# First layer of an interaction network: three of its seven product chunks from full-precision passes to passes on high and low parts

**Profiler page.** The page is one execution under the profiler, slowest core; times in us unless marked ns, Lnnn a source line. Parts: engine busy times, 40 slices in busy tenths (PEclk is TensorE's granted clock), DMA queues, the critical chain, the costliest instruction groups (busy, mean ns, idle before and its releaser), DMA issues.

```text
span 673.5 us, 11218 instructions
## 1 busy us (share of the span) xinstructions
PE 642.9 (95%) x2602; PEld 474.0 (70%) x2602; DVE 564.0 (84%) x878; ACT 543.4 (81%) x1909; POOL 406.4 (60%) x474
## 2 busy tenths in 40 slices
PE   3689999999999999999999999999999999998998
PEld 2656777777767677777767776777676777776874
DVE  3438888989898899989798979998898989899890
ACT  2339789989797989889798979897988888899773
POOL 7555896767767575766766667767575434152700
PEclk9799999999999999999999999999999999999999
DMA  8245523333323242322323332323142330110000
GB/s 289 21 75 127 137 27 70 57 75 57 76 50 81 45 83 45 63 67 32 89 32 71 56 75 54 77 51 80 44 79 47 54 73 6 32 54 0 1 0 1
DMA packets 89556, 41.30 MB, mean 61 GB/s; under 512 B 80240, under 2 KB 83312, under 8 KB 87383
## 3 DMA queue, kind: packets, MB, share of 16 engines
q1 hardware_dynamic: 82498, 39.49, 26.7%
q0 software_dynamic: 5120, 1.29, 2.3%
q10 hardware_dynamic: 1904, 0.15, 0.2%
HBM read 36.39 MB, written 1.81 MB: 57 GB/s over the span
## 4 chain that ended last, share of the span: by engine, by line
PE 74%; ACT 15%; DVE 5%; issue 3%; DMA 1%; DVEq 0%; ACTq 0%; SPq 0%; another core or an unknown queue 0%
PE yb L997 16%; PE yb L1001 16%; PE yb L998 16%; PE p L962 13%; ACT yb L666 12%; PE pq L974 5%; DVE x L837 2%; ACT x1h L649 1%; PE yb L1110 1%; PE p L1055 1%; PE p L1087 1%; DVE acc L831 1%; DMA gram<-in_L_rec_W_dram 1%; PE p L1085 1%; PE p L1083 1%
## 5 line engine op out<-in xcount | busy, mean ns | idle before, releaser
L666 ACT ACTIVATE yb<-yb,x0t 128x128 f32<-128x128 f32 x1728 | 465.4, 404 | 79.6 <-PE yb L1001 68.1
L831 DVE TENSOR_TENSOR acc<-acc,yb 128x512 f32<-128x512 f32 (+1 forms) x512 | 324.3, 670 | 45.1 <-ACT yb L666 40.0
L997 PE MATMUL yb<-w1h,x1h 128*128 128x512 f32 (+1 forms) x640 | 304.2, 475 | 6.8 <-DVE acc L831 4.9
L1001 PE MATMUL yb<-w1h,x1l 128*128 128x512 f32 (+1 forms) x640 | 247.5, 387 | 0.0
L998 PE MATMUL yb<-w1l,x1h 128*128 128x512 f32 (+1 forms) x640 | 247.2, 386 | 0.0
L445 POOL DMA_INDIRECT emb<-in_table_dram,idx x160 | 152.6, 954 | 52.5 <-issue 45.7
L997 PEld LDWEIGHTS yb<-w1h,x1h 128*128 128x128 f32 x640 | 120.1, 188 | 69.1 <-DVE acc L831 32.4
L998 PEld LDWEIGHTS yb<-w1l,x1h 128*128 128x128 f32 x640 | 120.5, 188 | 44.8 <-issue 24.7
L492 POOL TENSOR_TENSOR bdiag<-mask,x0t 128x312 f32<-128x312 f32 x64 | 45.6, 713 | 157.2 <-PE pq L974 156.6
L516 POOL TENSOR_TENSOR late<-late,x0r 117x512 f32<-117x512 f32 (+1 forms) x105 | 132.5, 1294 | 9.4 <-DMA late<-x_scratch 9.2
L1001 PEld LDWEIGHTS yb<-w1h,x1l 128*128 128x128 f32 x640 | 120.1, 188 | 24.9 <-DVE x1l L792 0.4
(11 more groups left out here) (108 smaller groups left out, 305.9 us busy)
## 6 DMA issues: line engine op xcount, KB each, us to landing
late<-x_scratch SPq DMA_DIRECT2D x45, 312.0 KB
late<-x_scratch SPq DMA_DIRECT2D x30, 234.0 KB
x0r<-x_scratch SPq DMA_DIRECT2D x15, 234.0 KB
emb<-in_table_dram,idx POOLq DMA_INDIRECT x160
gram<-in_L_rec_W_dram SPq DMA_DIRECT2D x1, 2496.0 KB
late<-x_scratch SPq DMA_DIRECT2D x15, 156.0 KB
x_scratch<-emb SPq DMA_DIRECT2D x75, 20.0 KB
w2t<-in_L_rec_W_dram SPq DMA_DIRECT2D x1, 1280.0 KB
```

Of the source, the lines that this page charges most:

```text
L666: op = act.activation(part, part, ACT.Copy, scale=x0t[u][:, t, j:j + 1])
L831: dve.tensor_tensor(part, part, parts(y_bank(t, m), n), ALU.add).then_inc(summed, 1)
L997: pe.matmul(y[:, 0:w], hi, w1h[:, at:at + w], start=True, stop=False)
L1001: pe.matmul(y[:, 0:w], lo, w1h[:, at:at + w], start=False, stop=True).then_inc(bank_ready, 1)
```

**Old kernel.**

| | before |
| --- | --- |
| time, median of 3 runs | 674.43 us (673.49 to 675.2) |
| the profiled execution's own time | 675.25 us |
| its span in the profile | 673.5 us |
| TensorE matmul busy | 642.9 us (95%) |
| VectorE busy | 564.0 us (84%) |
| ScalarE busy | 543.4 us (81%) |
| GpSimd busy | 406.4 us (60%) |
| chain that ended last | TensorE 74%, ScalarE 15%, VectorE 5%, issue 3% |
| line 962, first-layer matmul, 224 records (two for each chunk) | 114.6 us busy |
| lines 997, 998, 1001, second-layer matmuls, 640 each | 304.2, 247.2 and 247.5 us busy |
| line 516, GpSimd pair products, 105 | 132.5 us busy, mean 1294 ns |
| line 666, ScalarE scales, 1728 | 465.4 us busy, mean 404 ns; idle before them, mostly for line 1001, 79.6 us |

**Computes.**

```python
def _cin_layer(X0, Xi, W, b):
    H = W.shape[0]                       # 128
    Wr = W.reshape(H, F0_, Fi)           # F0_ = 39; Fi = 39 in the first layer, then 128
    return jnp.einsum('hjk,bjd,bkd->bhd', Wr, X0, Xi) + b[None, :, None]
Xi = X0
for W, b in Ws:                          # three layers
    Xi = _cin_layer(X0, Xi, W, b)
    res.append(Xi.sum(axis=2))
z = concatenate(res, axis=1)
h = relu(concatenate([z, dense_ctx], axis=1) @ W_top1 + b_top1)
h = relu(h @ W_top2 + b_top2)
y = h @ W_top3
```

**Change tried.** From group 2 on, chunks 3, 5 and 6 of the first layer no longer multiply `w0t` with `pairs` in full precision. Their weights are split once into high and low parts (`w0h`, `w0l`), ScalarE copies the high part of each of the three products into a float32r tile at the slots (0,3), (1,7) and (1,9), and GpSimd subtracts to give the low part. Chunks 3 and 5 take three passes: high times high, low weights times high, high weights times low. Chunk 6 has 78 rows, so 39 rows are free: two small DMA transfers put the pairs' high rows under the high rows and under the low rows, two others do so once for the weights' low rows, and two passes over 117 rows give the same three products. The other four chunks, and all chunks of groups 0 and 1, stay as they were.

```diff
@@ -94,6 +94,14 @@
 EARLY = 4
+THREE = (3, 5)
+STACKED = CHUNKS - 1
+SPLIT = THREE + (STACKED,)
+ACT_HIGH = {3: (0, 3), 5: (1, 7), 6: (1, 9)}
+FIRST_SPLIT = 2
 PLAIN = 8
 SPLIT_RING = 4
...
@@ -146,8 +154,8 @@
         x2 = [sb(f"x2_{u}", [P, HID]) for u in range(2)]
         bdiag = [sb(f"bdiag{u}", [P, TILE_B, GRAM]) for u in range(2)]
         spare = [sb(f"spare{i}", [P, BATCH], F32R) for i in range(8)]
-        ctx_w = sb("ctx_w", [CTX_ROWS, TOP1], F32R)
-        ctx_x = sb("ctx_x", [CTX_ROWS, BATCH], F32R)
+        ctx_wide = sb("ctx_wide", [P, TOP1], F32R)
+        ctx_tall = sb("ctx_tall", [P, BATCH], F32R)
         gram = sb("gram", [P, GRAM, BATCH])
         z0 = sb("z0", [P, BATCH])
         x1s = sb("x1s", [P, GROUP_B, DIM])
...
@@ -176,6 +184,13 @@
         zl = [spare[7][:, :], w1l[:, z1_at], w1l[:, z2_at]]
         h1 = [gram[:, H1_AT + c, :] for c in range(TOP1 // P)]
         h2 = [gram[:, H2_AT + c, :] for c in range(TOP2 // P)]
+        ctx_w = ctx_wide[0:CTX_ROWS, :]
+        ctx_x = ctx_tall[0:CTX_ROWS, :]
+        w0h = ctx_wide[:, :].rearrange("p (i h) -> p i h", h=HID)
+        w0l = ctx_tall[:, :].rearrange("p (i h) -> p i h", h=HID)
+        pair_h = [spare[2 * i] for i in range(len(SPLIT))]
+        pair_l = [spare[2 * i + 1] for i in range(len(SPLIT))]
+        low_tmp = pair_l[-1]
         shifted = [flat[:, 13312 + i * TILES * ROWS:13312 + (i + 1) * TILES * ROWS].rearrange("p (t r) -> p t r", t=TILES)
                    for i in range(4)]
...
@@ -276,6 +298,18 @@
             return T * N_SUM + SUM_ORDER.index(m) + 1
+        ACT_SPLIT = tuple(c for c in SPLIT if c in ACT_HIGH)
+        POOL_SPLIT = tuple(c for c in SPLIT if c not in ACT_HIGH)
+        def highs(g, c):
+            by = ACT_SPLIT if c in ACT_SPLIT else POOL_SPLIT
+            return (g - FIRST_SPLIT) * len(by) + by.index(c) + 1
+        def lows(g, c):
+            return (g - FIRST_SPLIT) * len(SPLIT) + SPLIT.index(c) + 1
         def at_least(T, n):
             return not isinstance(T, int) or T >= n
...
@@ -354,9 +388,25 @@
                 sp.dma_start(x0r[0:ROWS, :], bass.AP(first.tensor, first.offset, [[0, REPS], [GROUP_N, FIELDS], [1, GROUP_N]])
                              ).then_inc(x0r_in, 16)
+            def stack_pairs(g):
+                i = SPLIT.index(STACKED)
+                sp.wait_ge(pair_low, lows(g, STACKED))
+                sp.dma_start(pair_h[i][LAST_ROWS:ROWS, :].bitcast(F32), pair_h[i][0:FIELDS, :].bitcast(F32)).then_inc(pair_stacked, 16)
+                sp.dma_start(pair_l[i][LAST_ROWS:ROWS, :].bitcast(F32), pair_h[i][FIELDS:LAST_ROWS, :].bitcast(F32)).then_inc(pair_stacked, 16)
+            def stack_weights():
+                i = SPLIT.index(STACKED)
+                sp.wait_ge(w0_low, len(SPLIT))
+                sp.dma_start(w0h[LAST_ROWS:ROWS, i, :].bitcast(F32), low_tmp[0:FIELDS, 0:HID].bitcast(F32)).then_inc(w0_stacked, 16)
+                sp.dma_start(w0l[LAST_ROWS:ROWS, i, :].bitcast(F32), low_tmp[FIELDS:LAST_ROWS, 0:HID].bitcast(F32)).then_inc(w0_stacked, 16)
             def load_rolled(g, u):
                 for h, (c0, c1) in enumerate(((0, EARLY), (EARLY, CHUNKS))):
+                    if h == 1 and at_least(g, FIRST_SPLIT + 1):
+                        stack_pairs(g - 1)
                     sp.wait_ge(l0_done if h == 1 else l0_early, g)
                     for q in range(REPS):
                         n = c1 - c0 - (1 if q == REPS - 1 and c1 == CHUNKS else 0)
...
@@ -516,6 +568,29 @@
                 pool.tensor_tensor(pairs[0:rows, c, :], pairs[0:rows, c, :], x0r[0:rows, :],
                                    ALU.mult).then_inc(pairs_ready, 1)
+            def low_weights():
+                for i, c in enumerate(SPLIT):
+                    rows = ROWS if c < CHUNKS - 1 else LAST_ROWS
+                    dst = w0l[0:rows, i, :] if c != STACKED else low_tmp[0:rows, 0:HID]
+                    pool.wait_ge(w0_high, i + 1)
+                    pool.tensor_tensor(dst, w0t[0:rows, c, :], w0h[0:rows, i, :].bitcast(F32), ALU.subtract).then_inc(w0_low, 1)
+            def low_pairs(g, c):
+                if not at_least(g, FIRST_SPLIT):
+                    return
+                rows = ROWS if c < CHUNKS - 1 else LAST_ROWS
+                h, l = pair_h[SPLIT.index(c)], pair_l[SPLIT.index(c)]
+                if c in ACT_SPLIT:
+                    pool.wait_ge(pair_high, highs(g, c))
+                else:
+                    pool.wait_ge(pairs_ready, g * CHUNKS + c + 1)
+                    pool.tensor_copy(h[0:rows, :], pairs[0:rows, c, :]).then_inc(pair_high_by_pool, 1)
+                    pool.wait_ge(pair_high_by_pool, highs(g, c))
+                pool.tensor_tensor(l[0:rows, :], pairs[0:rows, c, :], h[0:rows, :].bitcast(F32),
+                                   ALU.subtract).then_inc(pair_low, 1)
             def period(g, u, after):
                 todo = list(range(PER_Q)) if after > 2 else []
...
@@ -532,15 +607,24 @@
                         if todo:
                             gather(1 - u, todo.pop(0))
                     if t == 0 and after > 0:
+                        for c in SPLIT:
+                            if c < EARLY:
+                                low_pairs(g + 1, c)
                         for c in range(EARLY, CHUNKS):
                             pair_chunk(g + 1, c)
+                    if t == 1 and after > 0:
+                        for c in SPLIT:
+                            if c >= EARLY:
+                                low_pairs(g + 1, c)
                     if t == TILES - 1 and after > 1:
                         for c in range(EARLY):
                             pair_chunk(g + 2, c)
+            low_weights()
             for c in range(EARLY):
                 pair_chunk(1, c)
             period(0, 0, 3)
+            pool.wait_ge(w0_stacked, 16 * 2)
             with pool.Fori(0, GROUPS // 2 - 2) as it:
                 period(it * 2 + 1, 1, 3)
                 period(it * 2 + 2, 0, 3)
...
@@ -654,6 +738,21 @@
                                pq[:, 0:TILE_B * GRAM].rearrange("p (b c) -> p c b", c=GRAM),
                                ACT.Copy).then_inc(gram_copied, 1)
+            def high_weights():
+                for i, c in enumerate(SPLIT):
+                    rows = ROWS if c < CHUNKS - 1 else LAST_ROWS
+                    op = act.activation(w0h[0:rows, i, :], w0t[0:rows, c, :], ACT.Copy)
+                    if c == STACKED:
+                        op = act.activation(w0l[0:rows, i, :], w0t[0:rows, c, :], ACT.Copy)
+                    op.then_inc(w0_high, 1)
+            def high_pairs(g, c):
+                rows = ROWS if c < CHUNKS - 1 else LAST_ROWS
+                act.wait_ge(pairs_ready, g * CHUNKS + c + 1)
+                act.activation(pair_h[SPLIT.index(c)][0:rows, :], pairs[0:rows, c, :], ACT.Copy).then_inc(pair_high, 1)
             def scale(g, t, u, m):
                 T = g * TILES + t
                 if t == 0 and m == ACT_BANKS[0]:
...
@@ -672,6 +771,11 @@
                     for m in range(BANKS):
                         if m in ACT_BANKS:
                             scale(g, t, u, m)
+                        if g == 0 and (t, m) == (0, 5):
+                            high_weights()
+                        for c in ACT_SPLIT:
+                            if more > 0 and g + 1 >= FIRST_SPLIT and (t, m) == ACT_HIGH[c]:
+                                high_pairs(g + 1, c)
                         if more > 0 and (t, m) == HIGH_SLOT:
                             high_part(g + 1, 1 - u)
                         first = isinstance(g, int) and g == 0
...
@@ -958,9 +1062,32 @@
                     pe.wait_ge(x1h_ready, g)
                     pe.wait_ge(x1l_ready, g)
                 rows = ROWS if c < CHUNKS - 1 else LAST_ROWS
-                pe.wait_ge(pairs_ready, g * CHUNKS + c + 1)
-                op = pe.matmul(p0[:, :], w0t[0:rows, c, :], pairs[0:rows, c, :],
-                               start=(c == 0), stop=(c == CHUNKS - 1))
+                if c in SPLIT and at_least(g, FIRST_SPLIT):
+                    i = SPLIT.index(c)
+                    h, l = pair_h[i][0:ROWS, :], pair_l[i][0:ROWS, :]
+                    wh, wl = w0h[0:ROWS, i, :], w0l[0:ROWS, i, :]
+                    if isinstance(g, int) and g == FIRST_SPLIT:
+                        if c == SPLIT[0]:
+                            pe.wait_ge(w0_low, len(SPLIT))
+                        if c == STACKED:
+                            pe.wait_ge(w0_stacked, 16 * 2)
+                    if c == STACKED:
+                        pe.wait_ge(pair_stacked, (g - FIRST_SPLIT + 1) * (16 * 2))
+                        pe.matmul(p0[:, :], wh, h, start=False, stop=False)
+                        op = pe.matmul(p0[:, :], wl, l, start=False, stop=True)
+                    else:
+                        if c in ACT_SPLIT:
+                            pe.wait_ge(pair_high, highs(g, c))
+                        else:
```

(18 more changed lines are left out.)

**After the run.** Faster: a run takes 1.1% less time than it did.

| | before | after |
| --- | --- | --- |
| time, median of 10 runs | 673.38 us (671.88 to 675.30) | 665.91 us (665.03 to 668.73) |
| the profiled execution's own time | 675.25 us | 664.03 us |
| its span | 673.5 us | 662.3 us |

The ratio is 0.9892, 95% interval 0.9876 to 0.9908: the change saves 7.5 us. The two profiled executions lie 11.2 us apart, more than the medians, since that of before is a long one and that of after a short one; sums taken from the two traces overstate the gain by that much.

A forecast was written before the change was run, and what follows sets the result against it. TensorE was taken to bound the steady part (busy 33.62 of 34 us). From 674.4 us, less 4.8 (chunks 3 and 5), less 1.4 (chunk 6), plus 1.4 (chunk 3's ScalarE copy), gives 669.6 us, range 664.5 to 677.0 us.

The forecast's parts named there:

- The reason given for most of the gain: In the 14 groups, shorter TensorE passes of chunks 3 and 5 should come through: 0.34 us a group, 4.8 us in all.
- Chunks 3 and 5, forecast at 0.17 us each a group: On TensorE, before the chain leaves it: three passes take 0.69 us instead of 0.86 us, saving 4.8 us in all.
- Chunk 6, forecast to give 0.10 us of its 0.40 us: Inside the ScalarE stretch: mostly a longer wait for ScalarE's banks, so a quarter of the gain counts, 1.4 us in all.
- ScalarE's 8 us in the chain: From 329.93 us on, the chain leaves TensorE for about 8 us and follows ScalarE, said to be behind.
- The charge for chunk 3's copy: In tile 0, a new ScalarE copy while ScalarE is catching up: costs 0.10 us a group, 1.4 us in all.

**Why the prediction was right, and where its reasons were not.**

The time was forecast at 669.6 us (664.5 to 677.0) from 674.4 us, faster, and it is 665.91 us against 673.38 us. The direction and the range hold. The reason given for most of the gain is not the main one. That the forecast came near is in part luck: most of the gain came from something the prediction did not have.

Below, a stretch is the time from one tile's Gram product on TensorE to the next: the first of a group holds chunks 0 and 1, the second 2 and 3, the third 4 and 5, the last chunk 6 and the seam, the step to the next group. Averages are over groups 2 to 14 of one trace each.

**The main cause.** The kernel before lost time to completion signals of TensorE that arrived up to 2.8 us late, in a burst about 1.2 us after the end of each group's last table gather on GpSimd. ScalarE, which is busy 28.54 of 34 us, sat idle until then for up to 1.8 us and was behind across the seam. The change adds GpSimd subtractions ahead of the last four gathers; that moves the gathers against TensorE's banks, and the bursts that cost time go (what is left: ScalarE starts a bank up to 0.8 us after its modelled end in three groups, and about 0.2 us after at the seam). One idle GpSimd subtraction of 1.06 us at that place, with nothing else of the change, took the kernel before from 672.16 to 666.36 us (ratio 0.9908, 0.9888 to 0.9927); the whole change, on another chip, has a ratio of 0.9892. Chunk 6's ScalarE copy alone gave 1.0006 and two SyncE transfers alone 1.0010. All the preparation with TensorE multiplying in full precision as before also ended the late signals (ratio 0.9676 on a chip where the kernel before takes 695 us).

**Chunks 3 and 5, forecast at 0.17 us each a group.** Right: the stretches that hold them fell from 8.99 to 8.83 us and from 8.97 to 8.80 us where nothing else stalled, and the two groups without gathers are 0.32 to 0.34 us shorter.

**Chunk 6, forecast to give 0.10 us of its 0.40 us.** Right that it is not on the path, and even that was too much: the stretch with it is 8.23 us with two passes for chunk 6 alone, and 8.23 us with the full-precision chunk and one idle GpSimd operation. By the chains of waits the seam has two paths of nearly equal length. With the full-precision chunk TensorE fills it (91% of the chain of waits of that kernel is TensorE's), and with two passes the chain leaves it for ScalarE's scales and VectorE's fold (TensorE 73%, ScalarE 11%, VectorE 7% with chunk 6 alone). In the whole change it is 8.36 us, 0.13 us longer than with the idle operation, so that part of what chunks 3 and 5 gave was given back there. This too goes with the gathers: in the two groups that have none it is 8.17 and 8.24 us, as in the kernel with the idle operation, and in the others 8.32 to 8.44 us. Net, a group of the changed kernel takes 35.06 us and one with the idle operation 35.26 us: all three chunks together bring 0.2 us a group, 2.6 us over thirteen groups, where the work taken off TensorE is 0.74 us a group.

**The step that failed: reading ScalarE's 8 us in the chain as load.** The prediction said that from 329.93 us on ScalarE "is behind" and that TensorE's saving there turns into a longer wait. It was behind because it had just been idle for 1.74 us, waiting for a bank that TensorE's timeline shows done 2.8 us before its start. The idle time before the chain's piece was in the trace and was not looked at. With it, the question would have been what holds the signal, and the lengths of the groups (35.5 or 36.5 us with the same instructions) would have shown that 1 us in seven of the eleven groups with gathers was neither ScalarE's nor TensorE's work.

**The charge for chunk 3's copy, forecast at 0.10 us in every group.** Wrong in kind: the stretch with this copy is 9.07 us before and after. The cost comes once, in group 1, as 1.6 us; that it is near the 1.4 us that were charged in all is luck. ScalarE, in program order, reaches the copy before GpSimd has made that product; its timeline after:

```profile
88.37 0.63 ACT L754 ACTIVATE spare<-late 117x512 fp32r<-117x512 f32 x1 [1.75 <-POOL late L568]
```

Group 1 grew from 38.13 to 39.74 us, and on the second chip from 39.11 to 43.26 us. With only chunk 6 changed, which has no copy at this slot, it is 38.37 us.

**The account in the two profiled executions** (spans 673.5 and 662.3 us, 11.2 us apart): thirteen groups at 36.04 less 35.06 us give 12.7 us, group 1 takes back 1.6 us, the rest is 0.1 us. Of the 12.7 us, 10.1 us is what the idle operation alone would give (36.04 less 35.26 us, thirteen times) and 2.6 us the passes. The medians are 7.5 us apart; that the late signals cost less in a usual run than in this trace is likely, but there is no trace of such a run.

**What stays open.** What in the gathers or beside them holds TensorE's signals back, no run here shows. One thing in the traces narrows it: GpSimd's instruction ends about 1.1 us before the DMA packets of its gather do, and every burst lies between 0.2 us before and 0.7 us after the end of the last gather's packets, wherever the gathers stand. But gather packets under way are not enough to hold a signal: with the idle operation, ScalarE started a bank 0.04 us after its modelled end while they moved. Why the delay depends so finely on the gathers' place is not known either. Counted from the second Gram product of a group, the gathers end at 15.6 us in the kernel before; with only chunk 6 changed (16.9 us) and with the idle operation (16.6 us) no group has a burst, with only chunks 3 and 5 changed (16.9 us) ten groups have one. Nor is it known why the same kernel loses 0.9 to 2.5 us in the third stretch on one chip and up to 1.3 us in the last on another. The idle operation was not run on the chip where the kernel before takes 692 us.

**What to carry to other kernels.**

When an engine shows up in the chain as being behind, look at the idle time just before its piece and set the producer's end beside the consumer's start: a gap that no work explains can be worth more than any instruction removed. When a change adds work to several engines and gains, run each added part alone, even as idle work, before the gain is put down to the part that was meant to bring it. And compare groups of one trace that hold the same instructions: different lengths point to a stall that timing alone can end.

**What the hardware showed that was not expected.**

- TensorE's completion signals arrived up to 2.8 us after the modelled end of the bank, four within 0.17 us, on one chip, and up to 3.6 us on another (3.9 us with two more transfers on SyncE's queue). The burst came 1.0 to 1.6 us after the end of GpSimd's last gather in a row, and from 0.2 us before to 0.7 us after the end of that gather's DMA packets, with the gathers in several different places; groups without gathers had none.
- The kernel before took 673.4 us on one chip and 691.8 to 695.2 us on another, while the changed kernel took 665.9 and 667.6 us on the same two. The granted clock does not account for it: 0.995 and 0.993 in the two traces of the kernel before. With the idle GpSimd operation, four runs lay within 1.1 us; with one ScalarE copy in its place, ten runs lay within 6.7 us (more runs spread wider by themselves, so this is a hint only).
- A full-precision matmul of 512 columns held the chain for 0.86 us and a high/low pass for 0.23 us, so three passes were 0.17 us cheaper than one such matmul.
